# A fused FFN, attention, FFN kernel: ScalarE's order of silu and cast, and the norm and preparation jobs of the first FFN laid out anew

## The diff under test

In both FFNs ACT takes the silu of piece f and only then the cast of piece f-1, with one cast left over at the end of a layer. In the first FFN: the loop over tiles 3 to 6 is unrolled; DVE no longer centres the rows of tiles 0 to 6 (but the very first job), it makes a bias of mean and RSTD (`norm_bias`), and ACT centres with `Identity` (`norm_center`); the jobs of a norm are placed by piece in a table (`NORMS`); POOL's comparisons for the ternary weights are made by DVE, and the pieces come in a new order; the searches for the largest weights (`MAXIMA`) are spread over pieces 9 to 29; the split of the attention weights moves from tiles 3 to 6 to tiles 4 to 7. PE gets small matmuls that nothing reads before its first work (`keep_warm`), takes the second total ahead of the first piece, and starts the down sums of a new tile when half of the last tile's residual is read.

```diff
-        CUT0 = 3
+        CUT0 = 4
...
+        TERNARY = {-1: [(0, 0), (1, 0)], 0: [(0, 1), (1, 1), (0, 2)], 1: [(2, 0)], 2: [(2, 1), (1, 2)], 4: [(0, 3), (1, 3)],
+                   5: [(2, 2)], 7: [(2, 3)]}
+        ORDER = [q for f in TERNARY for q in TERNARY[f]]
+
+        MAXIMA = {9: [(1, 0)], 13: [(0, 1)], 15: [(0, 0)], 18: [(2, 0), (3, 0)], 20: [(0, 2)], 21: [(3, 3)], 22: [(0, 3), (3, 1)],
+                  29: [(3, 2)]}
...
+        norm_job(1, 1, -1, 1, 2, 3, 3)
+        for n in range(1, TILES):
+            at = FC * n
+            if n < TILES - 1:
+                norm_job(2 * n, n + 1, at, at + 2, at + 3, at + 3, at + 3)
+                norm_job(2 * n + 1, n - 1, at + 4, at + 6, at + 7, at + 9, at + 9)
+            else:
+                norm_job(2 * n, n - 1, at + 3, at + 5, at + 6, at + 6, at + 7)
...
-            def compare(f):
-                for i, q in LESS[f]:
-                    gp.wait_ge(f_sc, (1, 4, 6)[i])
-                    raw, t = quarter(i, q)
-                    gp.tensor_scalar(t, raw, FNEG[:, i:i + 1], None, ALU.is_lt).then_inc(less, 1)
...
+            def norm_center(q, tile):
+                act.wait_ge(ln_nb, q)
+                if q == 1:
+                    act.wait_ge(ln_t0, DC)
+                else:
+                    act.wait_ge(ln_lo, q - 1)
+                for s in range(SUB):
+                    act.activation(XN[:, s // 2, :, s % 2, :], X[:, tile * (SUB * D) + s * D:tile * (SUB * D) + (s + 1) * D].rearrange("p (c d) -> p c d", c=DC),
+                                   ACT.Identity, bias=NB[:, s:s + 1], scale=RSTD[:, s:s + 1]).then_inc(ln_xn, 1)
...
+            def high(layer, n, f):
+                s = ff[layer]
+                j = FC * n + f
+                act.wait_ge(s["h_done"], j + 1)
+                wait(act, s["down_done"], j - 3)
+                act.copy(HH[:, f % 4, :], H32[:, f % 2, :]).then_inc(s["hh_done"], 1)
...
                     act.activation(SG[:, f % 2, :], UB[f % 2][:, :], ACT.Silu, scale=SU16[:, 0:1]).then_inc(s["silu_done"], 1)
...
-                    act.wait_ge(s["h_done"], j + 1)
-                    wait(act, s["down_done"], j - 3)
-                    act.copy(HH[:, f % 4, :], H32[:, f % 2, :]).then_inc(s["hh_done"], 1)
...
+                    if f > 0:
+                        high(layer, n, f - 1)
+                    elif not isinstance(n, int) or n > 0:
+                        high(layer, n - 1, FC - 1)
                     if layer == 0:
+                        for q, tile in norms("center", n, f):
+                            norm_center(q, tile)
+                        for q, tile in norms("hi", n, f):
+                            norm_hi(q, *turned_ahead(q))
                         weights(n, f)
...
+            def keep_warm(times):
+                for _ in range(times):
+                    pe.matmul(GB[1][:, 0:P], IDF[:, :], IDF[:, :], start=True, stop=True)
...
                 if f == 0:
-                    wait(pe, s["x_done"], SUB * n)
+                    wait(pe, s["x_done"], SUB * n - SUB // 2 if not isinstance(n, int) or n > 0 else 0)
...
                 for sub in range(SUB):
+                    if f == 0 and sub == SUB // 2:
+                        wait(pe, s["x_done"], SUB * n)
...
+            keep_warm(20)
             first_turn()
             total(0)
+            keep_warm(8)
+            total(1)
...
+            def norm_bias(q):
+                ve.wait_ge(ln_rs, q + 1)
+                ve.scalar_tensor_tensor(NB[:, :], MV[:, :, 0], -1.0, RSTD[:, :], ALU.mult, ALU.mult).then_inc(ln_nb, 1)
...
+            def ternary_piece(i, q):
+                raw, t = quarter(i, q)
+                ve.tensor_scalar(t, raw, FNEG[:, i:i + 1], None, ALU.is_lt).then_inc(less, 1)
+                ve.wait_ge(less, ORDER.index((i, q)) + 1)
+                ve.scalar_tensor_tensor(t, raw, FHALF[:, i:i + 1], t, ALU.is_gt, ALU.subtract).then_inc(tern[i], 1)
```

More of the change, by code:

```diff
@@ L120, in program @@
         RSTD = sb("RSTD", [P, 4], F32)
+        NB = sb("NB", [P, 4], F32)
         NEGHALF = sb("NEGHALF", [P, 4], F32)
@@ L161, in program @@
         tern = [sem(f"ternary_ready{i}") for i in range(3)]
-        f_tot, f_sc, tern_a, less = (sem(n) for n in ("f_total", "f_scales", "tern_first_cmp", "tern_cmp"))
+        f_tot, f_sc, less = (sem(n) for n in ("f_total", "f_scales", "tern_cmp"))
         a_sc_dve = sem("a_scale_steps")
@@ L166, in program @@
         w_hi, w_ready = sem("w_hi"), sem("attn_weights_ready")
-        ln_st, ln_mv, ln_ve, ln_rs, ln_xn, ln_hi, ln_lo = (
-            sem("ln_" + n) for n in ("stats", "meanvar", "vareps", "rstd", "xn", "hi", "lo"))
+        ln_st, ln_mv, ln_ve, ln_rs, ln_nb, ln_xn, ln_hi, ln_lo = (
+            sem("ln_" + n) for n in ("stats", "meanvar", "vareps", "rstd", "bias", "xn", "hi", "lo"))
         ln_x = [sem(f"ln_turned{i}") for i in range(2)]
@@ L228, in real, with norm_job, norms, turned_ahead @@
             return not isinstance(b, int) or 0 <= PAIRS * b + i - lag < STEPS
[L230 to L246, removed]
+        NORMS = {}
+        def norm_job(q, tile, stats, bias, center, hi, lo):
+            for work, piece in (("stats", stats), ("bias", bias), ("center", center), ("hi", hi), ("lo", lo)):
+                NORMS.setdefault((work, piece), []).append((q, tile))
+        norm_job(1, 1, -1, 1, 2, 3, 3)
[6 more added lines that the diff above has]
+                norm_job(2 * n, n - 1, at + 3, at + 5, at + 6, at + 6, at + 7)
+        def norms(work, n, f):
+            return NORMS.get((work, FC * n + f), ())
+        def turned_ahead(q):
+            return (q + 1) % 2, q // 2
         def ends(b):
@@ L373, in rstd, with ffn @@
                 gp.tensor_tensor(RSTD[:, :], VE[:, :], NEGHALF[:, :], ALU.pow).then_inc(ln_rs, 1)
-            def compare(f):
-                for i, q in LESS[f]:
-                    gp.wait_ge(f_sc, (1, 4, 6)[i])
-                    raw, t = quarter(i, q)
-                    gp.tensor_scalar(t, raw, FNEG[:, i:i + 1], None, ALU.is_lt).then_inc(less, 1)
-            def ffn(layer, n, jobs):
+            def ffn(layer, n):
                 s = ff[layer]
@@ L386, in ffn @@
                     gp.tensor_tensor(HL[:, f % 4, :], H32[:, f % 2, :], HH[:, f % 4, :], ALU.subtract).then_inc(s["hl_done"], 1)
[L387 to L390, removed]
+                    if layer == 0:
+                        for q, _ in norms("stats", n, f):
                             rstd(q)
@@ L438, in _ @@
             rstd(0)
-            compare(-1)
             rstd(1)
[L441 to L445, removed]
+            for n in range(TILES):
+                ffn(0, n)
             batches(gp, batch)
-            for_tiles(gp, lambda n: ffn(1, n, []))
+            for_tiles(gp, lambda n: ffn(1, n))
         @block.scalar
@@ L473, in ffn @@
                     act.activation(SG[:, f % 2, :], UB[f % 2][:, :], ACT.Silu, scale=SU16[:, 0:1]).then_inc(s["silu_done"], 1)
-                    if layer == 0 and isinstance(n, int) and n + f == 0:
+                    if layer == 0 and n + f == 0:
                         act.wait_ge(ffn_raw[2], 16)
                         act.activation(flat(TD), RD, ACT.Abs, accum_out=PSUMS[:, 2:3]).then_inc(f_part[2], 1)
-                    act.wait_ge(s["h_done"], j + 1)
-                    wait(act, s["down_done"], j - 3)
-                    act.copy(HH[:, f % 4, :], H32[:, f % 2, :]).then_inc(s["hh_done"], 1)
-                    for f0, _, ft, q, tile in jobs:
-                        if f == ft:
-                            norm_hi(q, *turned_ahead(n, f0))
+                    if f > 0:
+                        high(layer, n, f - 1)
+                    elif not isinstance(n, int) or n > 0:
+                        high(layer, n - 1, FC - 1)
                     if layer == 0:
+                        for q, tile in norms("center", n, f):
+                            norm_center(q, tile)
+                        for q, tile in norms("hi", n, f):
+                            norm_hi(q, *turned_ahead(q))
                         weights(n, f)
@@ L488, in weights @@
             def weights(n, f):
-                if isinstance(n, int) and n == 1:
-                    if f == 0:
+                h = FC * n + f - 10
+                if 0 <= h < HEADS // 2:
+                    if h == 0:
                         act.wait_ge(hs_in, 16)
                         act.wait_ge(attn_raw, 64)
-                    for h in range(2 * f, 2 * f + 2):
+                    for h in range(2 * h, 2 * h + 2):
                         act.mul(RO[:, h * D:(h + 1) * D], RO[:, h * D:(h + 1) * D], HS[:, h:h + 1]).then_inc(hs_mul, 1)
[L496 to L501, removed]
+                for i, piece in enumerate((2, 2, 5, 6)):
+                    if n >= CUT0 and f == piece:
+                        act.wait_ge(a_sc, 1)
+                        raw, hi, _, size, c = CUTS[i]
+                        cols = slice((n - CUT0) * size, (n - CUT0 + 1) * size)
```

(97 more changed lines are left out.)

## The computation

```
HEADS, KV_HEADS, DIM_HEAD = 16, 4, 128          # x: 16 x 256 x 256, float32
def ternary_quant(w):
    scale = mean(abs(w)) + 1e-8
    return clip(round(w / scale), -1, 1) * scale
def ffn(x):                                      # D_EXPERT = 1024
    up, gate = x @ ternary_quant(W_up).T, x @ ternary_quant(W_gate).T
    return (silu(up) * gate) @ ternary_quant(W_down).T
def attn(x):                                     # rotary, causal softmax, head_scale, then Wo
    ...
x = x + 0.5 * ffn(layernorm(x))
x = x + attn(layernorm(x))
x = x + 0.5 * ffn(layernorm(x))
```

## Baseline

| | |
|---|---|
| median of 3 runs | 1136.71 us (1136.65 to 1137.82) |
| the profiled execution | 1136.0 us, span 1134.2 us |
| PE busy over the span | 1073.0 us (95%) |
| DVE, ACT, POOL busy | 959.3 (85%), 790.2 (70%), 719.0 us (63%) |
| first matmul of the first FFN | starts at 13.75 us |
| first matmul of tile 1 | starts at 50.33 us |
| last gate matmuls of tile 7 | 221.89 us, 1.03 us long |
| H32 (L863) | 745 ns each, silu (L473) 0.68 us, cast (L479) 618 ns |
| head scaling on ACT, 128x256 (L495) | 498 ns each |

### Profiler output for the unedited kernel

One profiled execution on the slowest core, in us unless ns is written; L12 is line 12 of the kernel. 1 busy time (PEld: TensorE's weight loads), 2 busy tenths in 40 slices (PEclk: granted clock), 3 DMA queues, 4 the chain that ended last, 5 costly groups with the idle time before them and its releaser, 6 DMA issues.

```text
span 1134.2 us, 27100 instructions
## 1 busy us (share of the span) xinstructions
PE 1073.0 (95%) x8465; PEld 839.6 (74%) x8465; DVE 959.3 (85%) x2369; ACT 790.2 (70%) x1964; POOL 719.0 (63%) x886
## 2 busy tenths in 40 slices
PE   4697888979999999999999999999999998999998
PEld 2354555658888888888888888888888886555555
DVE  5787888699999999999999999999999997433433
ACT  4363665568878888878878788788787885554453
POOL 4653555567777777777777777777777773544443
PEclk9798999999999999999999999999999999999999
DMA  9421112134533443434344434334344344100101
GB/s 347 116 48 38 38 37 55 20 60 76 80 71 71 82 76 70 80 71 89 66 77 83 79 69 79 74 74 79 69 79 79 69 79 80 29 20 18 37 18 37
DMA packets 262130, 79.88 MB, mean 70 GB/s; under 512 B 249296, under 2 KB 260816, under 8 KB 261840
## 3 DMA queue, kind: packets, MB, share of 16 engines
q1 hardware_dynamic: 261664, 79.19, 33.8%
q10 hardware_dynamic: 432, 0.27, 0.1%
HBM read 12.85 MB, written 4.19 MB: 15 GB/s over the span
## 4 chain that ended last, share of the span: by engine, by line
PE 70%; issue 10%; POOL 8%; DVE 7%; ACT 3%; DMA 1%; DVEq 0%; POOLq 0%; ACTq 0%
PE bank L666 45%; PE bank L727 14%; POOL SCR L386 6%; PE bank L655 4%; PE bank L627 3%; PE bank L637 3%; DVE X L853 1%; DVE SCR L863 1%; ACT SCR L557 1%; DMA SCR<-ARENA 1%; ACT SCR L473 1%; DVE SCR L827 1%; DVE ARENA L1032 1%; ACT NHL L465 1%; POOL RSTD L373 1%
## 5 line engine op out<-in xcount | busy, mean ns | idle before, releaser
L414 POOL TENSOR_SCALAR SCR<-SCR,RI 128x128 f32<-128x128 f32 (+1 forms) x512 | 309.3, 604 | 44.0 <-DVE RI L1028 3.8
L399 POOL TENSOR_TENSOR SCR<-SCR 128x512 f32<-128x512 f32 x160 | 203.2, 1270 | 150.2 <-DVE SCR L993 148.9
L557 ACT ACTIVATE SCR<-bank,NM 128x128 f32<-128x128 f32 (+1 forms) x512 | 208.5, 419 | 125.4 <-DVE NM L1012 125.4
L386 POOL TENSOR_TENSOR SCR<-SCR 128x512 f16<-128x512 f32 x128 | 154.2, 1205 | 196.4 <-ACT SCR L479 196.2
L863 DVE SCALAR_TENSOR_TENSOR SCR<-SCR,CS,bank 128x512 f32<-128x512 f32 x128 | 95.3, 745 | 128.7 <-PE bank L637 90.4
L727 PE MATMUL bank<-SCR 128*128 128x128 f32 (+1 forms) x1024 | 193.2, 331 | 3.7 <-ACT SCR L557 3.7
L529 ACT COPY SCR<-bank 64x512 f32<-64x512 f32 x320 | 185.7, 580 | 13.8 <-PE bank L666 7.3
L1032 DVE TENSOR_TENSOR ARENA<-SCR,ARENA 128x768 f16<-128x768 f32 x128 | 187.8, 1467 | 4.3 <-ACT ARENA L564 3.4
L666 PE MATMUL bank<-WOH,ARENA 128*128 128x256 f16 x1024 | 188.5, 273 | 2.2 <-DVE ARENA L1023 1.3
L479 ACT CAST SCR<-SCR 128x512 f16<-128x512 f32 x128 | 79.1, 618 | 152.8 <-DVE SCR L863 102.9
L1012 DVE CUSTOM_DVE_ANT_0 bank<-bank,MASK,SCQ 128x128 f32<-128x128 f32 (+1 forms) x512 | 182.9, 417 | 0.8
(11 more groups left out here) (113 smaller groups left out, 1646.7 us busy)
## 6 DMA issues: line engine op xcount, KB each, us to landing
out<-X SPq DMA_DIRECT2D x7, 512.0 KB, 2.9
X<-in_x SPq DMA_DIRECT2D x1, 2560.0 KB, 10.4
ARENA<-in_wq SPq DMA_DIRECT2D x1, 2048.0 KB, 12.9
ARENA<-in_wo SPq DMA_DIRECT2D x1, 2048.0 KB, 18.1
SCR<-ARENA SPq DMA_TRANSPOSE x128, 3.6
X<-in_x SPq DMA_DIRECT2D x3, 512.0 KB, 9.6
X<-in_wu SPq DMA_DIRECT2D x1, 1024.0 KB, 6.8
X<-in_wg SPq DMA_DIRECT2D x1, 1024.0 KB, 9.0
```

The lines of the kernel that those rows point to most:

```text
L386: gp.tensor_tensor(HL[:, f % 4, :], H32[:, f % 2, :], HH[:, f % 4, :], ALU.subtract).then_inc(s["hl_done"], 1)
L399: gp.tensor_tensor(dst, M1[:, m, :], M2[:, m, :], ALU.add).then_inc(add, 1)
L414: last = gp.tensor_scalar(EX[:, par, lo:hi], EX[:, par, lo:hi], RI[:, par, c:c + 1], PS, ALU.mult, ALU.mult)
L557: last = act.activation(EX[:, par, 384 * hh + lo:384 * hh + hi], SBK[hh][:, lo:hi], ACT.Exp, bias=NM[:, par, c:c + 1], scale=-1.0, accum_o ...
```

## A guess before measuring

It took DVE to bound the first FFN's loop tiles, POOL tile 0, and PE the second FFN; 11 + 9.5 + 12 - 3, about 30 us saved, gave 1107 us, 8 times in 10 between 1099 and 1117.

## Timing with the edit

Change in run time: -2.7%.

The changed kernel takes 1105.59 us (1105.37 to 1106.24, 4 runs), beside 1136.68 us for the kernel before: ratio 0.9727, 95% interval 0.971 to 0.9744. Its profiled span is 1103.9 us.

What follows compares the result with a forecast made beforehand.

Steps and rivals of the forecast that it cites:

- the sum: Whole kernel: savings of 11, 9.5 and 12 us less 3 us lost, about 30 us; attention untouched.
- DVE's load: First FFN loop tiles: DVE busy 20.48 of 24.04 us; moving eight centrings takes 4.9 us from it per tile.
- the silu in front: First FFN: silu before the last cast, with the half residual wait, shortens what is left; no size of its own.
- Tile 0: First FFN, first tile: held by POOL's comparisons of 1.8 us; DVE takes them at some 0.8 us, 9 to 10 us less.
- Tiles 1 to 6: First FFN: tiles 1 and 2 from 56 to about 44 us, 12 less; four later tiles 2.8 us less each.
- the clock does not fall: First FFN, tiles 1 and 2: without long waits PE's clock, 0.87 before, stays up; part of the 12 us.
- The half wait: First FFN: waiting for half the residual helps shorten what PE's waits are left; no size of its own.
- the order of silu and cast: Second FFN: PE-bound, so the new order can give nothing; later casts are needed only three pieces on.
- The late splits: First FFN, tile 7: split weights end there and the first key projection waits for them, 2 to 3 us lost.

## Afterwards

### Why the prediction was right on the time, and where its reasons were wrong

**The time.** 1107 us was forecast, 1105.6 us measured, a gain of 31.1 us where the sum had 29.5 to 30. That the total is so near is partly luck, since its errors cancel: up to the last gate matmuls of the first FFN 36.7 us were saved where the terms made 32.5, and the second FFN gave 2.2 us where the sum had nothing; against that stand a wait of 7.4 us where 2 to 3 were put, and 0.9 us in attention. The causes were given less well than the sizes.

**The main cause.** The prediction said that DVE's load held a tile of the first FFN at 24.04 us, that moving eight centrings to ACT freed it, and that the silu in front only shortened what was left. The runs turn this round. With the centring put back on DVE the changed kernel takes 1109.4 us, 3.8 us more, and DVE is busy 20.44 of 20.90 us in a tile while PE is busy all 20.90. With the cast put back right behind its silu, and nothing else, it takes 1147.2 us, 41.6 us more. What had held the tile was the order in which ACT, DVE and POOL waited for one another: ACT stood still 85.7 us in front of casts in the first FFN, with later work behind them, against 6.3 us in the changed kernel. DVE's load is not free, but it is the small term: the 3.8 us.

**The order needs its layout.** The silu in front put alone into the kernel before makes it slower, 1143.2 us. The cast of a piece now comes after the next silu, POOL's low part after the cast, RSTD after the low part, and DVE waits for RSTD with the next H32 and the residual behind it (14.8 us between 100 and 210 us, where it was 5.8 us). In tiles 4 to 6 that is made up for, 23.7 us a tile against 24.0; the loss lies in tiles 0, 1 and 3, the last two with a longer wait for the residual and a lower clock. The new layout uses RSTD two pieces behind the statistics. Putting it one piece behind in the changed kernel with the centring on DVE costs 33.7 us (1109.4 to 1143.0); putting it two behind in the kernel before with the new order brings 1143.2 down to 1130.0 us. So the main cause of the gain is the pair, silu in front of the last cast and the norm's centring put later: without the new order 24.0 us are lost with the centring on DVE and 41.6 us with it on ACT, and without the later places 33.7 us. Two things stay open. The later place also puts a centring of 2.2 us behind the last tile's residual and no longer ahead of it, and no run tells this from the longer time for RSTD. And the pair is needed but is not all: by itself it brings the kernel before only 7 us down and its tiles 4 to 6 to 23.0 us, where PE waits 1.7 us at the start of each for the transpose of the tile's rows. In the changed kernel that norm's low part comes earlier and the wait is gone. A path from one run to the next is: kernel before 1137; the layout without the new order and with the centring on DVE 1133.3; the order added 1109.4; the centring on ACT added 1105.6.

**Tile 0.** Forecast 9 to 10 us less, 9.6 measured, and the reason given, POOL's comparisons, was wrong: with the comparisons back on POOL, tile 1 starts at 41.0 us in place of 40.2, and the whole costs 2.7 us. What tile 0 lost before was mostly the wait of 8.1 us for the transpose of tile 1's rows, until 50.33 us; in the changed kernel that norm's low part starts at 30.04 us instead of 43.59, and there is no such wait. In the kernel before, DVE waited only 2.3 us for POOL's comparisons in tile 0. So the size of this term was right by luck. That the early norm removed it is read from the two traces; it was not undone by itself.

**Tiles 1 to 6.** Forecast 12 us for tiles 1 and 2 and 2.8 us for each of the next four; measured 13.4 and 3.0. That the clock does not fall was right: PE's granted clock averages 1.00 (the 2.4 GHz level) in tiles 1 to 7, where it was 0.89 in tiles 1 and 2 before. In tile 1 that is nearly the whole gain: PE was busy 23.57 of 23.75 us, its first matmuls after the wait of 8.1 us at the lower level (1.89 us for four up matmuls in place of 1.03). Tile 2 gives 10.5 us by itself, 32.2 to 21.7. PE waited 4.2 us in it for the residual and 3.3 us for the chain behind the searches for the largest weights. The prediction did not name these searches. With the splits back in tiles 3 to 6, so that the searches end in tile 2 again, tile 2 takes 28.1 us and tile 3 1.5 us more: the searches' later end is a good part of this gain.

**The half wait.** PE starts a tile's down sums when half of the residual is read. The prediction left it unsized in the first FFN and overlooked it in the second, which has no term in its sum. With the whole wait put back the kernel takes 1110.0 us, 4.4 us more; 2.2 us of it lie in the second FFN (163.3 us in place of 161.2 from first to last up) and 1.3 us in the first. That the order of silu and cast gives nothing there was right: with the old order that stretch is 161.2 us as well. PE's 99.32 busy of 100 us hid this: a tile of that FFN took 21.1 us before and takes 20.8 us now. The prediction had 20.8 for the tile before, from a piece rounded to 2.6 us; 607 matmuls in 100 us are 37.9 pieces, and so 21.1 us a tile.

**The late splits.** Forecast 2 to 3 us lost, and PE waits 7.4 us for the last split. The timeline of the changed kernel shows how it comes about:

```profile
183.90 2.08 ACT L465 ACTIVATE SCR<-X,NB,RSTD 128x256 f32<-128x256 f32 x4
...
186.01 1.04 ACT L472 CAST NHL<-SCR 128x1024 f16<-128x1024 f32 x1
186.96 1.14 ACT L519 ACTIVATE WOH<-ARENA,AFAC 128x1024 f16<-128x1024 f32 x1
188.01 0.67 ACT L488 ACTIVATE SCR<-bank,SU 128x512 f32<-128x512 f32 x1
...
188.71 0.75 DVE L889 SCALAR_TENSOR_TENSOR SCR<-SCR,CS,bank 128x512 f32<-128x512 f32 x1 [3.19 <-ACT SCR L488]
189.26 3.25 POOL L388 TENSOR_TENSOR SCR<-SCR 128x512 f16<-128x512 f32 x2 [4.03 <-ACT SCR L480]
189.38 2.12 DVE L860 TENSOR_TENSOR NHL<-SCR,NHL 128x1024 f16<-128x1024 f32 x1
...
191.42 2.17 DVE L932 SCALAR_TENSOR_TENSOR WOL<-ARENA,AFAC,WOH 128x1024 f16<-128x1024 f32 x1
...
193.65 1.03 PE L688 MATMUL bank<-XX,WKH 128*128 128x256 f16 x4 [7.42 <-DVE WOL L932]
```

Centring, high part and split stand 4.1 us in front of the last silu on ACT, and the split's low part stands behind H32 and the norm's low part on DVE. The prediction named the late split, but did not add up the queue. The cost goes on a little in attention: in its first 50 us the granted clock averages 0.91, where it was 1.00 in the kernel before and is 1.00 with the splits in tiles 3 to 6, and attention takes 739.4 us up to the second FFN, against 738.5 and 738.4. With the splits in tiles 3 to 6 the kernel takes 1104.8 us, no clear difference: it saves the 7.4 us and this 1 us, but tiles 2 and 3 become 8.0 us longer, as the largest weights must then be known a tile earlier and PE waits 5.2 us for them. Late splits with late searches and early splits with early searches cost about the same; a way to have neither was not tried.

Not tried by themselves: the matmuls that keep PE busy at the start, the total taken ahead, the unrolled loop. The first up matmul starts 0.6 us earlier with all of them. The first gate matmuls still run at the lower clock (granted 0.51, 1.89 us for four, where four take 1.03 us at full clock), although 2.03 us of such filler stand before the second total; between lie gaps of 0.52 and 1.09 us.

### What to carry to other kernels

An engine that is busy 85% of a stretch is not shown to bound it (DVE's 20.4 us of work fitted under a tile of 20.9 us as well as under one of 24.0): look at what stands behind its waits, since in an in-order stream a wait for a slow answer also delays work that is ready. Before moving load, ask whether a ready operation (here a silu) stands behind one that waits (here a cast). When one operation is put later in a stream, follow the chain it feeds (cast, low part, RSTD, centring) and move the readers of that chain by as much, because either half of such a change alone can be slower than none. Then look for the next wait in line, here a transpose for which PE waits at the start of a tile.

### What the runs showed of the hardware that had not been expected

Operations of DVE that read two tensors from SBUF became longer beside POOL's subtraction, which reads SBUF too. The bias of 128x4 elements took 0.16 us alone and 1.11 us when it began during POOL's subtraction:

```profile
24.39 1.46 POOL L388 TENSOR_TENSOR SCR<-SCR 128x512 f16<-128x512 f32 x1 [2.46 <-ACT SCR L480]
24.76 1.11 DVE L880 SCALAR_TENSOR_TENSOR NB<-MV,RSTD 128x4 f32<-128x4 f32 x1
```

The norm's low part took 1.22 us at its shortest and 2.12 us beside two such subtractions, the second of which took 2.14 us in place of 1.16. H32, which reads one of its inputs from PSUM, stayed at 0.71 to 0.75 us, also where a subtraction ran beside it all the time. The Trainium skill, SBUF — State Buffer, section "SBUF: two separate sides", says that DVE and GpSimd share one port pair as an exclusive lock, which a DVE operation with two SBUF inputs needs against a GpSimd operation that reads SBUF. These durations agree with it: the small operation ends with the rest of the large one.
